# Transposes and a first MLP layer on four 64x64 tiles of TensorE, in a window-attention block

## The diff under test

Transposes of tokens, probabilities and heads in the attention, until now one transpose of 128x128, become four fp32 matmuls with an identity on 64x64 tiles; the upper half of the partitions goes to one PSUM bank and the lower half to another. The signals that a half or a window group was transposed become one signal for the whole. The first MLP layer becomes fp32 on 64x64 tiles with 64-row weights; the last 64 hidden channels of both windows share a chunk, in banks of their own. Its split of the operands is gone, and one VectorE copy evicts the transposed tokens. The second layer waits chunk by chunk, with the same number of matmuls. At the start fewer matmuls on zeros are run, and the keys of the second pair are masked right behind those of the first.

```diff
-        SHORT_TOKENS, SHORT_TURNED, SHORT_PROJECTED = 6, 4, 4
+        SHORT_TOKENS, SHORT_TURNED, SHORT_PROJECTED = 2, 3, 4
...
-            def turn_tokens(half):
-                for m in range(HALF):
-                    mm = pe.transpose(pair_ps[:, half, 128 * m:128 * m + 128],
-                                      normed[:, HALF * half + m, :, :].rearrange("p w c -> p (w c)"), ident)
+            def quarter_turns(target, source, widths=(64, 64)):
+                for b in range(2):
+                    rows = slice(64 * b, 64 * b + 64)
+                    for a, width in enumerate(widths):
+                        mm = pe.matmul(target(slice(64 * a, 64 * a + width), b), source[rows, 64 * a:64 * a + width],
+                                       ident[rows, rows], start=True, stop=True)
+                return mm
+
+            def turn_tokens():
+                for j in range(WIN):
+                    mm = quarter_turns(lambda out_rows, b: pair_ps[out_rows, b, TOK * j:TOK * j + TOK],
+                                       normed[:, j, :, :].rearrange("p w c -> p (w c)"))
                 mm.then_inc(turned, 1)
...
             def turn_probs(p):
 
                 wait(pe, probs_ok, p + 1)
+
+                wait(pe, probs_t_ok, 2 * p)
                 for e in range(2):
-
-                    wait(pe, probs_t_ok, 2 * (p - 1) + e + 1)
                     for h in range(HEADS):
-                        mm = pe.transpose(probs_t_ps[:, e, 128 * h:128 * h + 128],
-                                          probs[:, p % 2, e, h, :, :].rearrange("p a t -> p (a t)"), ident)
-                    mm.then_inc(probs_turned, 1)
+                        at = TOK * (HEADS * e + h)
+                        mm = quarter_turns(lambda out_rows, b: probs_t_ps[out_rows, b, at:at + TOK],
+                                           probs[:, p % 2, e, h, :, :].rearrange("p a t -> p (a t)"))
+                mm.then_inc(probs_turned, 1)
...
+            def turn_all_heads():
+                for part in range(2):
+                    for u in range(UNITS):
+                        at = TOK * (UNITS * part + u)
+                        mm = quarter_turns(lambda out_rows, b: pair_ps[out_rows, b, at:at + TOK], heads[:, part, u, :],
+                                           (64, C2 - 64))
+                mm.then_inc(heads_turned, 2)
...
-            def fc1_chunk(r, half, chunk):
-
-                wait(pe, hidden_ok, CHUNKS * (r - 1) + chunk + 1)
-                bank = fc1_ps[chunk]
-
-                pe.matmul(bank, wfc1_low[:, 128 * chunk:128 * chunk + 128], tokens2_high[:, half, :],
-                          start=True, stop=False)
-                terms = {0: ((wfc1_high[:, 0:128], 0),),
-                         1: ((wfc1_shared[:, 0, :], 0), (wfc1_shared[:, 1, :], 1)),
-                         2: ((wfc1_high[:, HID - 128:HID], 1),)}[chunk]
-                for weights, a in terms:
-                    mm = pe.matmul(bank, weights, tokens2_both[:, half, a, :], start=False, stop=(weights is terms[-1][0]))
+            def fc1(r, half):
+
+                wait(pe, hidden_ok, CHUNKS * (r - 1) + 2)
+                for a in range(2):
+                    rows = slice(PAD * a, PAD * a + PAD)
+                    for tile in range(2):
+                        units = slice(64 * tile, 64 * tile + 64)
+                        mm = pe.matmul(fc1_ps[a][units, :], wfc1[rows, units], tokens2_t[rows, half, :],
+                                       start=True, stop=True)
+                    mm.then_inc(fc1_mm, 1)
+
+
+                wait(pe, hidden_ok, CHUNKS * r)
+                if r < 3:
+                    wait(pe, x2_ok, 2 * BATCHES - 2 + r)
+                banks = fc1_last_ps(r)
+                for a in range(2):
+                    rows = slice(PAD * a, PAD * a + PAD)
+                    for part in range(2):
+                        columns = slice(256 * part, 256 * part + 256)
+                        mm = pe.matmul(banks[a][64 * part:64 * part + 64, 0:256], wfc1[rows, 128:HID],
+                                       tokens2_t[rows, half, columns], start=True, stop=True)
                 mm.then_inc(fc1_mm, 1)
 
 
-            def fc2(half):
-                for m in range(HALF):
-                    for chunk, own in ((1, slice(0, C2)), (0, slice(0, C)), (2, slice(C, C2))):
+            def fc2(r, half):
+                bank = fc2_ps[half]
+                pieces = bank[:, 0:HALF * C2].rearrange("p (s m a c) -> p s m a c", s=2, m=2, a=2)
+                for a in range(2):
+
+                    pe.wait_ge(hidden_ok, CHUNKS * r + a + 1)
+                    for m in range(HALF):
                         for tile in range(2):
                             rows = slice(64 * tile, 64 * tile + 64)
-                            mm = pe.matmul(fc2_ps[half][rows, C2 * m + own.start:C2 * m + own.stop],
-                                           hidden[:, half, chunk, 128 * m + rows.start:128 * m + rows.stop],
-                                           wfc2[:, chunk, own], start=(chunk == 1), stop=(chunk == 2))
+                            pe.matmul(bank[rows, C2 * m + C * a:C2 * m + C * a + C],
+                                      hidden[:, half, a, 128 * m + rows.start:128 * m + rows.stop], wfc2,
+                                      start=(a == 0 and m == 0), stop=False)
+
+                pe.wait_ge(hidden_ok, CHUNKS * r + CHUNKS)
+                for m in range(2):
+                    for a in range(2):
+                        for tile in range(2):
+                            rows = slice(64 * tile, 64 * tile + 64)
+                            at = 256 * a + 128 * m + rows.start
+                            mm = pe.matmul(pieces[rows, :, m, a, :], hidden[:, half, 2, at:at + 64], wfc2_last,
+                                           start=False, stop=(m == 1 and a == 1))
                 mm.then_inc(fc2_mm, 1)
...
-                    for half in range(2):
-
-                        wait(pe, heads_t_ok, 2 * n)
-                        wait(pe, qk_ok, 2 * n + 2)
-                        wait(pe, normed_ok, 2 * n + half + 1)
-                        turn_tokens(half)
+
+                    wait(pe, heads_t_ok, 2 * n)
+                    wait(pe, qk_ok, 2 * n + 2)
+                    wait(pe, normed_ok, 2 * n + 2)
+                    turn_tokens()
...
-            def tokens2_block_out(half):
-                act.activation(tokens2_high[:, half, :], turn2_ps, ACT.Copy).then_inc(tokens2_block_ok, 1)
-
-            def tokens2_high_out(half, a):
-                rows = slice(PAD * a, PAD * a + PAD)
-                act.activation(tokens2_both[rows, half, a, :], turn2_ps[rows, :], ACT.Copy).then_inc(tokens2_high_ok, 1)
-
-            def tokens2_out(half):
-                tokens2_block_out(half)
-                for a in range(2):
-                    tokens2_high_out(half, a)
...
             def gelu(r, half, chunk):
                 wait(act, fc1_mm, CHUNKS * r + chunk + 1)
-                act.activation(hidden[:, half, chunk, :], fc1_ps[chunk], ACT.Gelu).then_inc(hidden_ok, 1)
+                if chunk < 2:
+                    act.activation(hidden[:, half, chunk, :], fc1_ps[chunk], ACT.Gelu).then_inc(hidden_ok, 1)
+                elif r < 2:
+                    for a in range(2):
+                        ins = act.activation(hidden[:, half, 2, 256 * a:256 * a + 256], fc1_last_ps(r)[a][:, 0:256],
+                                             ACT.Gelu)
+                    ins.then_inc(hidden_ok, 1)
+                else:
+                    act.activation(hidden[:, half, 2, :].rearrange("p (a t) -> p a t", a=2), spare_ps[:, :, 0:256],
+                                   ACT.Gelu).then_inc(hidden_ok, 1)
...
-                dve.tensor_copy(wfc1_high[:, :], single_ps[:, 0:HID]).then_inc(wfc1_high_ok, 1)
-                dve.wait_ge(pads_made, 1)
-
-                dve.wait_ge(wfc1_high_ok, 1)
-                for a in range(2):
-                    rows = slice(PAD * a, PAD * a + PAD)
-                    dve.tensor_tensor(wfc1_low[rows, HID * a:HID * a + HID], single_ps[rows, 0:HID],
-                                      wfc1_high[rows, :].bitcast(F32), ALU.subtract)
-
-                    source = slice(0, 64) if a else slice(128, HID)
-                    ins = dve.tensor_copy(wfc1_shared[:, a, 64 * a:64 * a + 64], wfc1_high[:, source].bitcast(F32))
-                ins.then_inc(weights_ok, 1)
-
-
-            def mask_k(p, ready, count):
+                dve.tensor_copy(wfc1[:, :], single_ps[:, 0:HID]).then_inc(weights_ok, 1)
...
-            def tokens2_low(r, half, a):
-                own, other = slice(PAD * a, PAD * a + PAD), slice(PAD * (1 - a), PAD * (2 - a))
-
-                wait(dve, tokens2_high_ok, 2 * r + a + 1)
-                return dve.tensor_tensor(tokens2_both[other, half, a, :], turn2_ps[own, :],
```

(144 more changed lines are left out.)

4 lines of the change are left out of this document (removed).

## What the kernel has to compute

```python
h = layernorm(x, norm1_g, norm1_b)
hw = ...                                   # windows: (-1, 64, 48)
qkv = hw @ qkv_w + qkv_b                   # 48 -> 144
attn = einsum('bhnd,bhmd->bhnm', q * SCALE, k)
attn = softmax(attn + bias[None], axis=-1)
out = einsum('bhnm,bhmd->bhnd', attn, v)   # heads joined: 48 channels
x = shortcut + (out @ proj_w + proj_b)     # windows put back
h2 = layernorm(x, norm2_g, norm2_b)
mlp = gelu(h2 @ fc1_w + fc1_b) @ fc2_w + fc2_b   # 48 -> 192 -> 48
return x + mlp
```

## Where the time went without the edit

| | us |
|---|---|
| median of 3 runs (lowest, highest) | 126.71 (125.97, 127.6) |
| profiled execution: time / span of its slowest core | 125.98 / 124.0 |
| PE busy (share of span) | 110.1 (89%) |
| PE weight loads busy | 87.9 (71%) |
| DVE / ACT / POOL busy | 92.6 / 87.0 / 74.5 |
| PE's share of the chain that ended last | 71% |

### Its profile

How to read it: one execution, slowest core, us unless ns; L and a number is a source line. 1 busy time by engine, 2 the same in 40 slices (tenths; PEclk the granted TensorE clock), 3 DMA queues, 4 the chain that set the end, 5 groups by cost and what they waited for, 6 DMA issues and landing times.

```text
span 123.8 us, 4210 instructions; the slowest of 8 cores (121.3 to 124.0 us)
## 1 busy us (share of the span) xinstructions
PE 110.4 (89%) x1710; PEld 88.5 (71%) x1710; DVE 92.6 (75%) x264; ACT 87.0 (70%) x169; POOL 74.5 (60%) x142
## 2 busy tenths in 40 slices
PE   5699975999499998999998999988697999999990
PEld 2159854986478895789877787767495879887790
DVE  5776276599987999679996889999369949666511
ACT  4021665668768998579989579978957777797710
POOL 7082808708685758864488656798899699500000
PEclk9999999599999999999999999999999999999999
DMA  3999910000000000000000000000000030221104
GB/s 100 162 281 341 305 69 3 0 0 5 0 8 0 3 5 0 5 0 5 3 5 0 5 0 0 5 0 0 5 0 0 19 113 0 69 64 64 51 21 127
DMA packets 3346, 5.70 MB, mean 46 GB/s; under 512 B 256, under 2 KB 2688, under 8 KB 3200
## 3 DMA queue, kind: packets, MB, share of 16 engines
q1 hardware_dynamic: 3328, 5.45, 15.4%
HBM read 3.88 MB, written 1.57 MB: 44 GB/s over the span
## 4 chain that ended last, share of the span: by engine, by line
PE 65%; DVE 11%; ACT 7%; POOL 7%; DMA 4%; issue 3%; SPq 1%; DVEq 0%; POOLq 0%
PE probs_t_ps L603 11%; PE scores_ps L525 8%; PE mixed_ps L555 8%; PE probs_t_ps L539 6%; PE single_ps L511 5%; POOL lowered L450 5%; DMA first_weights<-first 4%; PE scores_ps L594 3%; PE single_ps L616 3%; PE pair_ps L502 3%; DVE biased L1051 3%; PE pair_ps L578 3%; PE pair_ps L562 3%; PE pair_ps L490 3%; DVE row_top L1056 2%
## 5 line engine op out<-in xcount | busy, mean ns | idle before, releaser
L450 POOL TENSOR_TENSOR lowered<-biased,row_top 128x768 f32<-128x768 f32 x16 | 23.6, 1472 | 20.2 <-DVE row_top L1056 20.1
L788 ACT ACTIVATE probs_t<-probs_t_ps 128x384 f32<-128x384 f32 x32 | 13.9, 486 | 5.6 <-PE probs_t_ps L539 5.4
L1051 DVE TENSOR_TENSOR biased<-scores_ps,other_weights 128x768 f32<-128x768 f32 x16 | 15.3, 955 | 3.4 <-PE scores_ps L525 3.4
L820 ACT ACTIVATE probs<-lowered 128x768 f32<-128x768 f32 x16 | 13.5, 844 | 5.9 <-POOL lowered L450 5.9
L555 PE MATMUL mixed_ps<-v_blocks,probs_t 128*64 128x34 f32 x384 | 14.3, 227 | 2.8 <-ACT probs_t L788 2.8
L555 PEld LDWEIGHTS mixed_ps<-v_blocks,probs_t 128*64 128x64 f32 x384 | 13.6, 143 | 3.8 <-issue 3.2
L1056 DVE TENSOR_REDUCE row_top<-biased 128x12 f32<-128x768 f32 x16 | 15.2, 953 | 0.6
L539 PE MATMUL probs_t_ps<-first_weights,probs 128*128 128x128 f32 x96 | 13.9, 282 | 1.5 <-ACT probs L820 1.4
L525 PE MATMUL scores_ps<-k_blocks,qk_t 64*64 64x192 f32 x256 | 14.1, 335 | 1.3 <-DVE k_blocks L1040 1.3
L603 PEld LDWEIGHTS probs_t_ps<-other_weights,hidden 128*64 128x64 f32 x384 | 13.3, 137 | 2.4 <-issue 2.4
L1080 DVE TENSOR_TENSOR tokens_both<-pair_ps,tokens_both 64x512 fp32r<-64x512 f32 x16 | 11.0, 689 | 4.3 <-ACT tokens_both L830 4.1
(11 more groups left out here) (104 smaller groups left out, 226.8 us busy)
## 6 DMA issues: line engine op xcount, KB each, us to landing
x<-x_back SPq DMA_DIRECT2D x1, 1536.0 KB, 12.8
out<-x SPq DMA_DIRECT2D x8, 192.0 KB, 2.0
x_in<-x_front SPq DMA_DIRECT2D x3, 384.0 KB, 8.2
other_weights<-other SPq DMA_DIRECT2D x1, 472.0 KB, 7.3
x_in<-x_front SPq DMA_DIRECT2D x2, 192.0 KB, 3.2
first_weights<-first SPq DMA_DIRECT2D x1, 241.5 KB, 4.7
```

What stands on the lines that cost most here:

```text
L450: pool.tensor_tensor(lowered[:, p % 2, :, :], biased[:, p % 2, :, :], broadcast(row_top[:, p % 2, :], 2, TOK), ALU.subtract).then_inc(lowe ...
L788: act.activation(turned_probs_out(e), turned_probs(e), ACT.Copy).then_inc(probs_t_ok, 1)
L820: act.activation(probs[:, p % 2, :, :, :, :].rearrange("p e h a t -> p a (e h) t"), lowered[:, p % 2, :, :].rearrange("p (a eh) t -> p a e ...
L1051: dve.tensor_tensor(biased[:, p % 2, :, :].rearrange("p (ae h) t -> p ae (h t)", h=HEADS), scores_ps[:, :, 0:2 * HEADS * TOK].rearrange("p ...
```

## Timing with the edit

Change in run time: +26.5%.

The changed kernel takes 159.42 us (158.69 to 159.74, 4 runs) against 126.34 us (124.84 to 127.6, 4 runs) before: 1.265 times as long, 95% interval 1.260 to 1.270, or 33.1 us more. The forecast was 122 us with a range to 133.

The account below looks back on a forecast made before the run. TensorE was taken to set the end. Dearer transposed blocks +2 us, fewer shape changes -2.7, first MLP layer -2.6 and no splitting -1.2 sum to -4.5 us: 122 us predicted, range 117 to 133.

Parts of the forecast that it names:

- The step of the prediction that failed: Attention: each of about 152 transposed blocks costs 0.125 us as four 64x64 matmuls, 0.015 more on some 130 path blocks, +2 us.
- a saving of 2.7 us: Attention: one change of tile shape in three goes away, about one for each of 16 pairs at 0.17 us, -2.7 us.
- The strongest way to the other side: Attention: 64x64 records stop at 0.028 us, a block takes 0.22 us, +14 us, kernel about 134 us; slower overall given 0.37.
- The first layer was to take 1.3 us a round: First MLP layer: 1.3 us a round on four tiles in place of 1.64, -0.3 us eight times, -2.6 us.
- the end of the splitting: Where the MLP begins: splitting on ScalarE and VectorE, with 0.68 us steps on the path, falls away, -1.2 us.
- dearer blocks: Attention: transposed blocks at 0.125 us, 0.015 us more on some 130 blocks of the path, +2 us.

## Review

### Why the prediction was wrong

The forecast was 122 us; the time is 159.42 us. The main cause is the transposition of the heads. Its matmuls alternate between tiles of 64x64 and 64x32, and with 32 such alternations a transposition takes 9.9 to 10.6 us where it took 1.05 us. Put into the kernel before by itself, this part made it 160.16 us against 126.83; taken out of the changed kernel by itself, it left 126.96 us against 126.4.

- **The step of the prediction that failed** is the one that priced every transposed block alike, 152 blocks at 0.125 us, those of the heads among them. For the others it held: 0.70 / 6 = 0.117 us a block of the probabilities, 0.93 / 8 = 0.116 us for the tokens of one batch. For the 24 blocks of heads it was 1.3 us each. The prediction had read the cost of a change of shape, about 0.2 us, from the profile, and counted it only between groups, as a saving of 2.7 us. The 96 steps inside the three transpositions stood in the diff (widths 64 and 32 in the inner loop) and had no term; at its own 0.2 us they come to 19 us. That the clock would fall through them had no term either.
- **The 33 us, added up.** Three transpositions of 9.93, 10.39 and 10.61 us in place of 3 * 1.05 are 27.8 us. The work behind each ran at half clock at first: behind the first one the probabilities, the value projection and the mix took 1.49, 1.48 and 1.20 us, where they take 0.70, 0.81 and 0.79 at full clock, 1.9 us more. Behind the second one, where the clock came back sooner, 1.49 and 1.41 us are 1.4 us more; behind the third 1.49, 1.48, 1.23 and 1.52 us in place of 0.70, 0.81, 0.79 and 0.81 are 2.6 us more. Together 33.7 us, against 33.1 measured. That it fits so closely is partly luck: the sum is of the slowest core alone and leaves out smaller terms of both signs, such as the half clock where the MLP begins (two pieces of the second layer took 1.88 and 1.31 us in place of 1.07 and 0.68) and the gain in the MLP.
- **What is slow in it is the step between tile shapes.** The same 32 matmuls, first all of 64 columns and then all of 32, took 2.16 us; in an order with a step after every second matmul 4.02 us, 0.13 us for each of the 14 additional steps. On 64x64 tiles throughout they took 1.16 us, 0.036 us a matmul. With a step after every matmul, at full clock, sixteen of them took about 3.8 us, 0.24 us each, which is 0.2 us more a step. The Trainium skill states in "TensorEngine Tiling (Array Packing)", Key Properties, that changing the tiling mode, not just the tile, drains the TensorE. The runs agree, and show that 64x64 to 64x32 is such a change.
- **The clock is the second part.** 3.7 us into the first transposition, and 2.9 and 2.5 us into the other two, the granted clock fell from 1.00 to 0.50, which is 1.2 GHz; a matmul then took 0.38 us, and the clock stayed down for the rest of the transposition and for 2.7 to 5.5 us behind it. At 0.24 us a matmul a transposition would have taken 7.7 us; it took about 10. So of the 33.7 us about 20 are the steps at full clock (3 * 7.7 - 3 * 1.05) and about 14 the halved clock, an estimate from these rows. In the order with half the steps the transposition lasted 4.02 us and the clock stayed at full speed, although it had fallen earlier than that in the changed kernel; here the 64 records were spread over 4 us, there over about 10. That kernel took 135.42 us. What exactly makes the clock fall is not shown; that it fell in these three places only with a step after every matmul is.
- **The strongest way to the other side was the wrong one.** It was that small records stop at 0.028 us, a block then costs 0.22 us, and the kernel takes 134 us. They do not stop there: 48 records on four tiles took 0.70 us, 0.0146 us each. The Trainium skill gives each matmul about 60 cycles of overhead in "TensorEngine Tiling (Array Packing)", Instruction Overhead, which would be an estimated 0.025 us at 2.4 GHz; with four tiles in use the runs show 35 cycles a record, so here it is no limit for the array as a whole.
- **The MLP was forecast to gain 3.8 us and gained 2.0.** The first layer was to take 1.3 us a round and gain 2.6 us in all; the prediction's own rows, 1.5 times 0.91 us, give 1.37 us and 2.2 us. It took 1.45 us in place of 1.64: 0.19 us a round, 1.5 us. The direction was right, the size not. With the end of the splitting, and the heads transposed as before, the MLP from the last heads' transposition to the last addition is 29.8 us (88.57 to 118.41) in place of 31.8 (86.54 to 118.31), both on cores at full clock.
- **The attention was forecast to gain 0.7 us (2.7 saved in changes of shape, 2 lost in dearer blocks) and lost.** With the heads as before, a batch took 17.63 us against 16.75. TensorE waited 3.7 us in all for the evicted probabilities where it waited 2.8, and 2.4 us for exponentials in place of 1.4. In three of four pairs of a batch the mix with the values took 0.78 us in place of 0.67 for the same 24 records, which by itself takes back 1.3 us over 12 pairs (an estimate from these two rows). It started 0.14 us after the eviction in front of it had ended, where it had 0.45 us to spare before, and the eviction started 0.95 us after the transposition in place of 0.58. That fits the one signal for a whole transposition, where there were two, but the signals alone were not changed in any run. So the 2 us of the MLP and the loss in the attention cancel, and the rest of the change came to a ratio of 1.003 (0.999 to 1.008), where it was forecast to bring 4.5 us.

### What to carry to other kernels

When a change cuts matmuls into smaller tiles, read the tile shape of every matmul in the order of issue, odd widths at the edge above all: a step of shape cost 0.13 to 0.2 us here, four to six times a small matmul (0.036 us). Either take the full width and let the additional columns fall into rows that nobody reads, or run one shape after the other. Look at the granted clock of a stretch where PE is "100% busy" with few records: here PE was shown as busy throughout, started 8 records per us, and was at half clock after 2.5 to 3.7 us.

### What was not expected of the hardware

- PE's busy share hides the steps: the windows of the slow stretch show PE busy 1.00 of 1.00 us with 7 to 11 records in them, and 75 in the same length elsewhere.
- One matmul between two steps of shape and two matmuls between two steps took nearly the same time, 0.24 and 0.25 us, both at full clock.
- With the heads on 64x64 tiles throughout, 2836 matmul records in all, TensorE waited 0.8, 0.7 and 0.2 us in three places for nothing that the profile shows; the kernel before, with 1710 records, has no such wait on any core. The order with all 64 columns first has the same 2836 records and one such wait of 0.3 to 0.6 us. The form with the heads as before, 2668 records, was 2.2 us faster in the medians than that one (126.96 and 129.21 us, taken on different occasions; ratios to the kernel before 1.003 and 1.019). That the supply of instructions is what it waits for is a guess that no run here tests.
